# Delta stage: outputs and lower-left products from pairs of f16, the last high part and the taps one turn later, and the norms' statistics on two engines

## The diff under test

Five things are edited. (1) LA is kept once, not for two units in turn, and for each of its four blocks that outputs and the lower-left product use, ACT writes a high f16 part and POOL the low one (four casts and four subtractions of 128x512 a turn). (2) The solution W is kept as a pair of f16 (W16 from ACT as before, Wl16 cast by DVE instead of the sum in f32), and each of the 16 f32 products of a turn becomes three f16 products. (3) Gb, the broadcast rows of decays, has one buffer instead of two. (4) The high part of the last chunk of the next qkv weights and the scaling of its convolution taps stand at the head of the following turn on ACT, once in four turns; DVE's low part moves behind four other steps. (5) In the four norm stages, ACT takes the statistics of 5 of the 16 tiles, in two passes with accumulation (mean, then squares about it); in norm4 it also takes the first scaling of these 5.

```diff
+STATS_BY_ACT = 5
...
-                for i in range(NT):
+                for i in range(SA, NT):
                     ve.tensor_scalar(X[:, i, :], X[:, i, :], iM[:, i:i + 1], None, ALU.mult).then_inc(sca.sem, 1)
-            for i in range(NT):
+            for i in range(SA, NT):
                 if guarded:
-                    dve.wait_ge(sca.sem, sca.at(i + 1))
+                    dve.wait_ge(sca.sem, sca.at(i + 1 - SA))
                 ve.bn_stats(st[:, i, :], X[:, i, :]).then_inc(stats.sem, 1)
-            for i in range(NT):
-                dve.wait_ge(stats.sem, stats.at(i + 1))
+            for i in range(SA, NT):
+                dve.wait_ge(stats.sem, stats.at(i + 1 - SA))
                 ve.bn_aggr(mv[:, i, :], st[:, i, :]).then_inc(mom.sem, 1)
-            dve.wait_ge(mom.sem, mom.at(NT))
+            dve.wait_ge(squares.sem, squares.at(SA + 1))
+            ve.tensor_scalar(mv[:, 0:SA, 0], sm[:, 1, :], -1.0, None, ALU.mult).then_inc(moved.sem, 1)
+            ve.tensor_scalar(mv[:, 0:SA, 1], sm[:, 2, :], 1.0 / D, None, ALU.mult).then_inc(moved.sem, 1)
+            dve.wait_ge(mom.sem, mom.at(NT - SA))
+            dve.wait_ge(moved.sem, moved.at(2))
...
+            if guarded:
+                act.wait_ge(gd.sem, gd.at(2))
+                for i in range(SA):
+                    nc.scalar.activation(X[:, i, :], X[:, i, :], ACT.Copy, scale=iM[:, i:i + 1]).then_inc(sact.sem, 1)
+
+            for i in range(SA):
+                if guarded:
+                    act.wait_ge(sact.sem, sact.at(i + 1))
+                nc.scalar.activation(junk[:, i, :], X[:, i, :], ACT.Identity, accum_out=sm[:, 0, i:i + 1])\
+                    .then_inc(sums.sem, 1)
+            act.wait_ge(sums.sem, sums.at(SA))
+            nc.scalar.activation(sm[:, 1, :], sm[:, 0, :], ACT.Copy, scale=-1.0 / D).then_inc(squares.sem, 1)
+            act.wait_ge(squares.sem, squares.at(1))
+            for i in range(SA):
+                nc.scalar.activation(junk[:, i, :], X[:, i, :], ACT.Square, bias=sm[:, 1, i:i + 1],
+                                     accum_out=sm[:, 2, i:i + 1]).then_inc(squares.sem, 1)
...
-        Gb = sb("Gb", [P, 2, 2, 512])
+        Gb = sb("Gb", [P, 2, 512])
...
-        LA = sb("LA", [P, 2, 4, 2, 384])
+        LA = sb("LA", [P, 4, 768])
+        Ah, Al = sb("Ah", [P, 2, 3, 4, P], F16), sb("Al", [P, 2, 3, 4, P], F16)
+        Bh, Bl = sb("Bh", [P, 4, P], F16), sb("Bl", [P, 4, P], F16)
...
-        W, W16 = sb("W", [P, 2, 4, P]), sb("W16", [P, 4, P], F16)
+        W16, Wl16 = sb("W16", [P, 2, 4, P], F16), sb("Wl16", [P, 2, 4, P], F16)
...
+        L00, L10, A00, A10, A11 = 128, 256, 384, 512, 640
+        split_from = (A00, A10, L10, A11)
+
+        def split_to(n, u, part):
+            return (Bh, Bl)[part][:, :, :] if n == 2 else (Ah, Al)[part][:, u % 2, min(n, 2), :, :]
...
+                def split_low(n):
+                    after("ahi", n + 1, 1)
+                    if n != 2:
+                        after("o", 2, -1)
+                    else:
+                        after("sv", 4, 0)
+                    by_sequencer()
+                    gp.tensor_tensor(split_to(n, it.u(1), 1), LA[:, :, split_from[n]:split_from[n] + P],
+                                     split_to(n, it.u(1), 0), ALU.subtract).then_inc(g["alo"].sem, 1)
+
                 if it.has(1):
+                    split_low(0)
                     after("v", 2, 1)
                     after("sv", 1, 0)
                     by_sequencer()
                     gp.tensor_copy(V16[:, :, :], values[it.u(1) % 2][:, :, 0, :]).then_inc(g["v16"].sem, 1)
                 if it.has(2):
                     conv_far("v1")
+                if it.has(1):
+                    split_low(1)
...
                 if it.has(1):
                     low_L(0)
-                    low_L(1)
+                    split_low(2)
                 if it.has(2):
                     after("sv", 7, 0)
                     by_sequencer()
                     gp.tensor_copy(left(XT[:, it.u(2) % 2, :, :], 0),
                                    bc(half1(ident16[:, :], 0, 0), 1, 8)).then_inc(g["xti"].sem, 1)
+                if it.has(1):
+                    low_L(1)
+                    split_low(3)
...
-                    sc.activation(flat(W16[:, :, :]), bank[2][:, :], ACT.Copy).then_inc(g["u0"].sem, 1)
+                    sc.activation(flat(W16[:, k, :, :]), bank[2][:, :], ACT.Copy).then_inc(g["u0"].sem, 1)
+
+                def split_high(n):
+
+                    if not it.has(1):
+                        return
+                    after("la", 8, 1)
+                    if n != 2:
+                        after("o", 2, -1)
+                    else:
+                        after("sv", 4, 0)
+                    sc.activation(split_to(n, it.u(1), 0), LA[:, :, split_from[n]:split_from[n] + P], ACT.Copy)\
+                        .then_inc(g["ahi"].sem, 1)
...
-                def next_conv():
-
-                    if it.u(2) == 3 and it.has(2):
-                        after("taps", 8, 2)
-                        after("far", 4, 2)
-                        conv_weights(it.kh(2) + 1)
+                def next_turns_weights():
+
+                    if it.u(1) == 3 and it.has(1):
+                        after("qj", 4, 1)
+                        high("qkv", 3, it.kh(1) + 1)
+                        after("taps", 8, 1)
+                        after("far", 4, 1)
+                        conv_weights(it.kh(1) + 1)
...
                 output_squares(1, -1)
+                next_turns_weights()
...
                 gate(0)
+                split_high(0)
+                split_high(1)
                 conv_tap("v1")
                 level_x(1, 1)
                 next_qkv(0)
                 next_qkv(1)
+                split_high(2)
+                split_high(3)
...
-                next_qkv(3)
-                next_conv()
...
-                    after("o", 2, -1)
+                    after("ll", 1, 0)
+                    after("alo", 3, 0)
...
                     after("s", 3, 1)
+                    after("ll", 2, 0)
+                    after("alo", 4, 0)
                     for q in range(4):
                         b_ = q // 2
                         src = bank[6][:, b_ * 256:(b_ + 1) * 256].rearrange("p (a i) -> p a i", a=2)
-                        ve.scalar_tensor_tensor(LA[:, it.u(1) % 2, q, :, 256:384], src,
+                        both = LA[:, q, :].rearrange("p (a i) -> p a i", i=P)[:, 0:6:5, :]
+                        ve.scalar_tensor_tensor(both, src,
...
-                    after("u0", k + 1, 0)
-                    ve.tensor_tensor(W[:, k, :, :], W16[:, :, :], heads(bank[2]), ALU.add).then_inc(g["w"].sem, 1)
+                    ve.tensor_copy(flat(Wl16[:, k, :, :]), bank[2][:, :]).then_inc(g["w"].sem, 1)
...
-                value_weights(3)
...
+                value_weights(3)
...
+                def split_product(out, q, n, k, start, stop):
+                    high, low = (split_to(n, it.u(0), part)[:, q, :] for part in (0, 1))
+                    te.matmul(out, high, W16[:, k, q, :], start=start, stop=False)
+                    te.matmul(out, high, Wl16[:, k, q, :], start=False, stop=False)
+                    return te.matmul(out, low, W16[:, k, q, :], start=False, stop=stop)
+
                 def times_L(blk, k):
                     if not it.has(0):
                         return
                     if blk == 1:
+                        after("u0", 1, 0)
                         after("w", 1, 0)
+                        after("alo", 3, 0)
                     else:
                         after("u0", k + 1, 0)
                         after("ll", k + 1, 0)
                     for q in range(4):
                         out = bank[2][:, q * P:(q + 1) * P]
                         if blk == 1:
-                            last = te.matmul(out, LA[:, it.u(0) % 2, q, 0, P:2 * P], W[:, 0, q, :], start=True,
-                                             stop=True)
+                            last = split_product(out, q, 2, 0, True, True)
                         else:
-                            te.matmul(out, Lt16[:, it.u(0) % 2, 2 * q + k, :], W16[:, q, :], start=True, stop=False)
-                            last = te.matmul(out, Ll16[:, 2 * q + k, :], W16[:, q, :], start=False, stop=True)
+                            te.matmul(out, Lt16[:, it.u(0) % 2, 2 * q + k, :], W16[:, k, q, :], start=True, stop=False)
+                            last = te.matmul(out, Ll16[:, 2 * q + k, :], W16[:, k, q, :], start=False, stop=True)
...
                     for q in range(4):
-                        last = te.matmul(bank[OUT[0]][:, q * P:(q + 1) * P], LA[:, it.u(0) % 2, q, 1, 0:P],
-                                         W[:, 0, q, :], start=True, stop=True)
+                        last = split_product(bank[OUT[0]][:, q * P:(q + 1) * P], q, 0, 0, True, True)
                     last.then_inc(g["o"].sem, 1)
 
```

(54 more changed lines are left out.)

## The program it belongs to

```python
x = _layernorm(x + _L0_attn_ref(x, ...))
x = _layernorm(x + _L0_xattn_ref(ctx, ctx, x, ...))   # norm1
x = _layernorm(x + _L0_ffn_ref(x, ...))               # norm2
x = _layernorm(x + _L1_attn_ref(x, ...))              # norm3, after the delta stage
x = _layernorm(x + _L1_xattn_ref(x, ctx, ctx, decay)) # norm4 (guarded)
x = _layernorm(x + _L1_ffn_ref(x, W1, W2))

def step(state, inp):                  # in _L1_attn_ref, per token and value head
    q_t, k_t, v_t, g_t, b_t = inp
    state = state * jnp.exp(g_t)[..., None, None]
    kv_mem = jnp.einsum('bhkv,bhk->bhv', state, k_t)
    delta = (v_t - kv_mem) * b_t[..., None]
    state = state + k_t[..., None] * delta[..., None, :]
    out = jnp.einsum('bhkv,bhk->bhv', state, q_t)
    return (state, out)
```

## Baseline

| what | value |
|---|---|
| time, median of 3 | 3491.84 us |
| the profiled execution: time, span | 3496.09 us, 3494.4 us |
| TensorE (PE) busy | 3089.3 us (88%) |
| VectorE (DVE) busy | 2625.7 us (75%) |
| ScalarE (ACT) busy | 2128.0 us (61%) |
| GpSimd (POOL) busy | 1517.3 us (43%) |
| mean granted TensorE clock | 0.952 |
| mean of one ACT copy to f16 of 128x512 (L1797) | 594 ns |
| mean of one POOL sum of two 128x506 operands (L1620) | 1089 ns |

### One profiled run, no edit

The page is one execution under the profiler, slowest core; times in us unless marked ns, Lnnn a source line. Parts: engine busy times, 40 slices in busy tenths (PEclk is TensorE's granted clock), DMA queues, the critical chain, the costliest instruction groups (busy, mean ns, idle before and its releaser), DMA issues. The chain is left out here.

```text
span 3494.4 us, 77166 instructions
## 1 busy us (share of the span) xinstructions
PE 3089.3 (88%) x29261; PEld 2182.4 (62%) x29280; DVE 2625.7 (75%) x4740; ACT 2128.0 (61%) x5446; POOL 1517.3 (43%) x1853
## 2 busy tenths in 40 slices
PE   6999788447999999999999999999999999993186
PEld 4666565324777777777777777777777777772143
DVE  3444479884878878788787887878878788776887
ACT  4444310135777777777777777777777777764454
POOL 1111177214646555465554655546555455540000
PEclk9999999777999999999999999999999999996599
DMA  4000011001010001101000101101111010101201
GB/s 193 13 13 1 3 42 42 27 21 46 19 39 32 26 32 28 35 32 26 32 33 30 32 26 32 38 25 32 26 32 43 20 34 23 32 8 49 96 1 49
DMA packets 42858, 118.97 MB, mean 34 GB/s; under 512 B 6032, under 2 KB 10256, under 8 KB 39184
## 3 DMA queue, kind: packets, MB, share of 16 engines
q1 hardware_dynamic: 42512, 114.25, 10.3%
HBM read 109.70 MB, written 4.54 MB: 33 GB/s over the span
## 5 line engine op out<-in xcount | busy, mean ns | idle before, releaser
L2030 DVE TENSOR_TENSOR delta_Pb<-delta_bank,delta_lev 128x512 f16<-128x512 f32 x448 | 310.9, 694 | 201.0 <-PE delta_bank L2360 201.0
L1600 POOL TENSOR_SCALAR_AFFINE_SELECT delta_LA<-delta_LA 128x512 f32<-128x512 f32 x128 | 81.6, 637 | 798.6 <-DVE delta_LA L2059 763.6
L2022 DVE SCALAR_TENSOR_TENSOR delta_F<-delta_bank,delta_cw,delta_F 128x510 f32<-128x510 f32 (+1 forms) x512 | 381.5, 745 | 57.8 <-ACT delta_far L1838 40.3
L2334 PE MATMUL delta_bank<-delta_xh,delta_qkvh 128*128 128x512 f16 x1024 | 390.4, 381 | 4.6 <-DVE delta_qkvl L1995 3.1
L2334 PE MATMUL delta_bank<-delta_xl,delta_qkvh 128*128 128x512 f16 x1024 | 390.4, 381 | 0.0
L2334 PE MATMUL delta_bank<-delta_xh,delta_qkvl 128*128 128x512 f16 x1024 | 390.3, 381 | 0.0
L1620 POOL TENSOR_TENSOR delta_F<-delta_F,delta_far 128x506 f32<-128x506 f32 x256 | 278.8, 1089 | 192.7 <-DVE delta_F L2022 192.7
L1832 ACT ACTIVATE delta_F<-delta_bank,delta_cw 128x512 f32<-128x512 f32 x256 | 175.2, 684 | 264.4 <-PE delta_bank L2334 264.2
L2047 DVE CAST delta_XT<-delta_bank 128x512 f16<-128x512 f32 x384 | 263.3, 686 | 85.2 <-PE delta_bank L2379 85.0
L1797 ACT ACTIVATE delta_Xi<-delta_bank 128x512 f16<-128x512 f32 x320 | 190.1, 594 | 155.1 <-PE delta_bank L2375 155.0
L2319 PE MATMUL delta_bank<-delta_zh,delta_xh 128*128 128x256 f16 x1024 | 280.2, 274 | 0.6 <-ACT delta_gz L1860 0.6
(11 more groups left out here) (364 smaller groups left out, 9310.8 us busy)
## 6 DMA issues: line engine op xcount, KB each, us to landing
delta_Gb<-g_rows SPq DMA_DIRECT2D x64, 512.0 KB, 5.3
delta_st_qkv<-in_Wqkv SPq DMA_DIRECT2D x17, 1024.0 KB, 8.5
conv_T<-filters SPq DMA_DIRECT2D x32, 256.0 KB, 3.0
delta_st_zo<-in_Wz SPq DMA_DIRECT2D x16, 512.0 KB, 9.0
delta_st_zo<-in_Wout SPq DMA_DIRECT2D x16, 512.0 KB, 6.6
ffn_ahead_W<-in_W SPq DMA_DIRECT2D x2, 4096.0 KB, 17.1
conv_ahead_C<-in_ctx_rev SPq DMA_DIRECT2D x1, 6144.0 KB, 27.2
attn_xt<-in_xT SPq DMA_DIRECT2D x8, 512.0 KB, 5.0
```

The source lines that it names most:

```text
L2022: ve.scalar_tensor_tensor(dst, src, cw_tap(i, 3 - lag), dst, ALU.mult, ALU.add)\
L2030: ve.tensor_tensor(left(Pb[:, lvl, :, :], lvl), comp(bank[5], lvl), bc(lev[:, lvl, :].rearrange("p (n s) -> p n s", s=1 << lvl), 1, 8), AL ...
L2334: ins = te.matmul(bk[:, :], ww[:, QKV[job], kc, :], xx[:, kc, tok:tok + 512], start=(m == 0), stop=(m == 11))
```

## A guess before measuring

The prediction took TensorE to bound the delta stage and DVE to set the norms' end: 3491.8 less 51 (58 saved, 7 lost to waits) less 15 for the norms gives 3426 us, range 3411 to 3450.

## On the chip

New time over old: 0.9848, so faster.

The kernel after the change takes 3438.41 us (median of 4 runs, 3436.53 to 3439.01) beside 3491.33 us for the kernel before on the same chip: a ratio of 0.9848, 95% interval 0.9835 to 0.9860, so 53 us less. The span of the profiled execution is 3437.2 us, PE is busy 3012.3 us (88%), DVE 2629.4 us (76%), ACT 2289.1 us (67%), POOL 1829.4 us (53%), and the mean granted clock is 0.954 (0.952 before), so the clock explains nothing.

A forecast was written before the change was run, and what follows sets the result against it.

The forecast's parts named there:

- The term of the list: Delta stage, TensorE: 16 f32 products (3.5 us) become 48 f16 products (2.6 us), saving 0.9 us a turn, 58 us over 64 turns.
- The term of the waits: Delta stage: a shorter PE list leaves the chain of short steps less slack, so new waits lose 7 us, leaving 51 us.
- POOL waits 12 us a turn: Delta stage: POOL waits 763.6 us in all for the new LA; the late subtractions can run in that gap.
- The norms: Norm stages: DVE sets the end; five of 16 statistics leave it in four norms, 13.6 us, with other moves about 15 us.
- ACT's ten passes should take less than DVE's eleven tiles: Norm stages: ACT's passes for its five statistics were expected to take less time than DVE's remaining eleven tiles.
- the moved weight part and the taps: Delta stage: moving the weight part should be worth nothing, as the rows are wanted a turn after their load.
- The single buffer of decay rows: Delta stage: one Gb buffer should be worth nothing, as the rows are wanted a turn after their load.
- The way to a slower end: Delta stage: added ACT and POOL steps delay the last value conv's sum; PE waits 1.5 us a turn, 3515 us; slower 0.04.

## Looking back

### Why the prediction was near, and where it was off

The prediction was 3426 us in a range of 3411 to 3450; measured are 3438.4 us. It had three terms: 58 us from a shorter TensorE list, 7 us of them lost to new waits, 15 us from the norms. The main cause of the outcome is the first, and all three sizes were off: the list by 14 us one way, the waits by 20 us and the norms by 4 us the other way. That the sum missed by only 12 us is in part luck, as the first error covers much of the second.

The main cause: in three of four turns of the delta stage TensorE's fixed list sets the length of a turn but for a few tenths of a microsecond, and 16 f32 products of 128 columns became 48 f16 products that together stand shorter, 2.67 us in place of 3.79 us a turn. Ordinary turns fell from 36.13 to 34.99 us, and the stage from 2376.2 to 2331.3 us. Adding a fourth f16 product to each of the 16 lengthened the list by 57 us, of which some 17 us went into waits that were there already; with another wait that it lengthened by about 40 us the kernel took 76 us more by the ratios, 3517.55 us, and was slower than before the change.

The term of the list was too small. The prediction took 0.22 us for each f32 product from two that followed one another. The first of an f32 group behind f16 products takes 0.31 us, and there are three groups a turn: 1.12 us a turn were saved and not 0.9 us, 72 us over 64 turns and not 58. The Trainium skill's page "FP8 and Floating Point Precision", section "TensorE Precision Notes", has true f32 as four passes through the array; the distance of 0.22 us against 0.055 us agrees with it.

The term of the waits, 7 us, was worked out from no row, and it is the step that failed: about 27 us went (72 less the 45 that the stage gave). Nearly all of it lies in one turn of four, the one in which the next key head's weights are split; that turn should have shrunk by 1.14 us and grew by 0.41 us, 16 times 1.55 us, 25 us. The prediction saw that POOL waits 12 us a turn and put the subtractions there, but two of the four cannot wait so long: they stand just ahead of and behind the sum for the last value conv, where POOL had had pauses of only 1.80 and 0.77 us. Leaving POOL's four subtractions out (the products with a low part then read the high part) brought 17 us back with TensorE's list unchanged: 3421.83 us. They cost in two ways at once. The sum came late, so that ACT waited 1.5 us for it and TensorE 1.1 us for ACT; and DVE's two low parts took 2.48 us in place of 1.80 us while POOL worked. With both subtractions put behind that sum the first went and the second took its place, and the kernel took 3438.94 us, as before. Placing two of ACT's casts later instead left the wait as it was and cost 14 us by the ratios in other turns. The excess of that turn that stays without POOL's subtractions, 0.6 us more than in the kernel before and 10 us over 16 turns, I put down to DVE's unchanged list under a shorter turn; that part is argued from DVE's waits, and no run tested it alone.

The norms gave 11 us, not 15. The step was "ACT's ten passes should take less than DVE's eleven tiles": ACT begins with a table load of 1.28 us and needs 8.4 us in norm1, DVE 7.4 us, so DVE waited 1.0 us for ACT. The run with the norms alone measured 13 us, 8 to 18 us in its interval, which holds either number; the 11 us are the traces'.

One step held in a run: the moved weight part and the taps are worth nothing, and with them put back the kernel took 3437.73 us. The single buffer of decay rows shows no wait in the trace; it was not tried by itself. The way to a slower end that the prediction named, POOL's late sum delaying ACT and then TensorE, is the one that came, but only in one turn of four, at 1.1 us there and not 1.5 us in each.

### What to carry to other kernels

Where one engine's list sets the turn, price the whole group that is replaced from its first start to the start of what follows, not two neighbours inside it. Idle time of an engine is room only at the place where it lies: look at whether the added work can stand there, and look first at the heaviest turn, since a pipeline that is even in three turns of four may have no slack in the fourth. When mending one late engine changes nothing, look at which wait took its place before giving up the theory, and remove the suspected work itself.

### What the runs showed of the hardware

- The same DVE cast of 128x512 from f32 to f16, from SBUF to SBUF, took 0.43 us in an ordinary turn after the change, 0.79 us in one before it and 1.44 us with the fourth product. The last begins at the same time as a POOL subtraction of 1.15 us and ends 0.29 us after it. The second begins 0.11 us after a POOL cast of 128x512 (2118.63, 0.62 us) and ends 0.28 us after it. In the first, the cast starts at 2127.28 and POOL's small copy of 128x8, which takes 0.19 us elsewhere, starts at 2127.33 and takes 0.43 us. In these three places the one that was first, or POOL where both began together, took its usual time and made the other wait. The Trainium skill's page "SBUF — State Buffer", section "Who interferes with whom", says of the port pair that DVE and GpSimd share that whoever issues first holds it for the whole instruction and the other is blocked. It also says that a DVE instruction with two SBUF inputs contends with a GpSimd instruction that reads SBUF; the low parts of the weights (two SBUF inputs), at 2.48 us with POOL's subtractions and 1.80 us without, agree.
- So a few tenths of a microsecond in the time at which an instruction starts decide whether it takes 0.43 or 1.44 us. In ordinary turns the change gained from that (a short wait for the cast went, 0.22 us, as the next point shows), and the fourth product lost by it.
- A short wait of TensorE need not show as idle time, because a matmul's modelled end lies some 0.16 us behind the start of the next one (0.40 us long, 0.24 us apart): before the change, 0.46 us stood between the starts of `level_a` and the products with t (2119.12 and 2119.58), against 0.24 us after it (2127.67 and 2127.91), so 0.22 us of wait stood there with no wait on record.
